# Graph network on one core: node work between attention layers as one grouped program, with the layer's bias in the table rows and the next layer's weights built during the edge stage

## The chip, the cores and the metric

One core of a Trainium2 chip runs the whole program in one launch. The metric is the device time of that launch in microseconds. Engines are called by their names in the profile: PE is TensorE (PEld its weight loads), DVE is VectorE, ACT is ScalarE, POOL is GpSimd, SP is SyncE; a q behind a name is the engine's own queue.

## The reference, cut to what matters

Four graph layers follow each other on 3125 nodes of 128 features and 53125 edges (sorted by destination, self-loops included); behind each stand a residual and a normalisation over features. The first block holds three attention convolutions (l0a, l0b, l0c), the second two (l1a, l1b). The edges of the three carry a further self-loop (the "own edge" of the code). One convolution and the first block are:

```
h = (x @ W).reshape(N, H, C)
al_s = (h * a_src).sum(-1)
al_d = (h * a_dst).sum(-1)
e = leaky_relu(al_s[src] + al_d[dst], 0.2)
ex = exp(e - m[dst])                      # m: maximum per destination
alpha = ex / (denom[dst] + 1e-16)         # denom: sum per destination
out = segment_sum(alpha[:, :, None] * h[src], dst) + b

h = elu(gat_conv(x, W0, as0, ad0, b0))    # l0a: 128 -> 4 heads x 64
h = elu(gat_conv(h, W1, as1, ad1, b1))    # l0b: 256 -> 4 heads x 64
out = gat_conv(h, W2, as2, ad2, b2)       # l0c: 256 -> 1 head x 128
```

l1a and l1b have 128 inputs and 4 heads of 32, with relu between them; there a node without edges counts too. Two further graph layers, of another kind, follow.

## The kernel before, in words

Nodes lie in 25 blocks of 128 (`NB`), block by block in the free dimension of three tiles: `X` (the features), `Z` (264 columns a block: the projected rows) and `acc` (264 columns: the sums over edges). `Y`, the input of the next layer, lies in the memory of the ring into which edges are gathered. A first stage (`setup`) sorts the edges into 440 tiles of 128 (24 chunks, mostly of 20 tiles).

Each attention layer is an edge stage (`gat_edges`) with node work ahead of it. In the edge stage POOL issues one indirect DMA for each tile (L854) that fetches 128 rows of the layer's table from device memory into the ring of three chunks; PE, DVE and ACT turn a chunk into softmax weights, and PE adds each tile into its block by a one-hot product (L1006), which DVE adds to `acc` (L910). The first edge stage (`build=True`) also makes masks and one-hots that the later ones read back; there SP first reads `meta`, the indices that the gathers need (L829). In the others SP's first transfer is `ODT` (L844).

The node work is a row of separate programs. Each `nc.Block()` ends when all engines have met, so the next one starts after the last of them. Between l0a and l0b they are:

- `own_factors` (L1500): the own edge's share and the sums' share, `f1` and `f2`.
- `elu_out` (L1529): in five chunks of five blocks, POOL multiplies `Z` by `f2` (L1546) and adds the bias (L1549), DVE multiplies `acc` by `f1` (L1559), adds the two (L1561) and closes the elu (L1556), ACT does relu and exp (L1572, L1574).
- `gat_layer` (L1450): `loads_of` brings weights, two attention vectors and the bias (SP, 4 DMAs, L1398); `weights` folds the vectors into `WA` on DVE (L1465 to L1469); `node_matmul` (L511) goes over 25 blocks: DVE copies a block and takes `less` off (L526), PE transposes it (L541), ACT evacuates (L560), PE multiplies by `WA` (L551), DVE evacuates into `Z` (L568); `tables` computes the own logit, clears `acc` (L1480) and splits the destination terms in three (L1484 to L1488); `store_table` writes the table in one DMA and waits for it (L1411 is the line in the profile).

For l0c the same programs run with 130 output columns in place of 264. For l1a, `last_out` and `add_norm` stand ahead of `gat_layer`; for l1b, `relu_out` (L1630, built on `heads_out`, L1493).

The order on each queue is the order of the code; there is no scheduler. Engines wait for each other through counting semaphores; `link` makes DVE wait for its own last instruction.

## Time and profile before

| what | value |
|---|---|
| device time, median of 3 runs | 5826.71 us (5821.5 to 5828.23) |
| the profiled execution: its own device time | 5810.84 us |
| its span, first to last instruction | 5809.1 us |
| mean granted TensorE clock | 0.652 of full speed |
| busy share of the span: PE, DVE, ACT, POOL | 58%, 59%, 32%, 61% |
| data moved | 492.40 MB, 85 GB/s on average |

The span begins with the first instruction and ends with the last; the device time has 1.7 us more around it. A busy share is an average over setup, seven edge stages and the node work between them, so what an edit is worth is read from the timeline of its own stage. The granted clock is 1.00 at the full 2.4 GHz and 0.50 at 1.2 GHz; values between are a mix of the two.

### The profile page before, as it was taken

What the parts mean: (1) busy time and instruction counts of PE and PEld (TensorE: products, weight loads), DVE (VectorE), ACT (ScalarE), POOL (GpSimd) and SP (SyncE); (2) the same over time, 40 slices, a digit from 0 to 9 for tenths busy, and PEclk for the clock granted to TensorE, in tenths of its full rate; (3) what the DMA queues carried; (4) which work ended last, traced back from release to release, by engine and by line L of the source; (5) the groups of instructions that cost most, each with busy time, mean ns of one, the idle gap of its engine ahead of it and who ended that gap; (6) DMA issues with size and microseconds to landing.
All of it is one profiled execution on the core that took longest, in us unless ns stands there. A gap on an engine that the chain in (4) does not pass through costs nothing. (4 is left out here: it accounts for less than half of the span.)

```text
span 5809.1 us, 77012 instructions
## 1 busy us (share of the span) xinstructions
PE 3364.0 (58%) x19314; PEld 2715.4 (47%) x19314; DVE 3420.7 (59%) x11138; ACT 1873.5 (32%) x4993; POOL 3558.5 (61%) x3547
## 2 busy tenths in 40 slices
PE   5877447776277773566626665466633677624443
PEld 5777335554255552444525554355532555523333
DVE  8766457777566665445554545354474787753334
ACT  1222157785133442343414443244421222110000
POOL 0777567772477762777627774677704777227773
PEclk9887667887667776555655555555556655655555
DMA  5333254442244441222312222322212333211112
GB/s 226 112 105 105 63 124 122 125 120 45 69 121 121 122 101 28 75 80 80 55 48 80 75 81 40 84 75 81 74 17 85 126 127 119 55 28 53 53 53 39
DMA packets 297195, 492.40 MB, mean 85 GB/s; under 512 B 117381, under 2 KB 202706, under 8 KB 291523
## 3 DMA queue, kind: packets, MB, share of 16 engines
q0 software_dynamic: 125952, 291.63, 19.8%
q1 hardware_dynamic: 170819, 195.85, 10.7%
q8 instruction: 177, 2.90, 0.2%
q14 instruction: 247, 2.02, 0.1%
HBM read 398.47 MB, written 88.83 MB: 84 GB/s over the span
## 5 line engine op out<-in xcount | busy, mean ns | idle before, releaser
L1006 PE MATMUL bank<-ring,O 128*128 128x264 f32 (+2 forms) x4400 | 1346.0, 463 | 468.2 <-DVE acc L910 444.2
L910 DVE TENSOR_TENSOR acc<-acc,bank 128x264 f32 (+2 forms) x2200 | 758.6, 345 | 1137.9 <-PE bank L1006 895.6
L1006 PEld LDWEIGHTS bank<-ring,O 128*128 128x128 f32 x4400 | 985.4, 282 | 740.4 <-DVE acc L910 585.6
L1052 ACT ACTIVATE Otmp<-iota_f,meta 128x128 bf16<-128x128 f32 x2200 | 694.3, 386 | 0.0
L1169 POOL DMA_INDIRECT ring<-table_l,meta x440 | 423.5, 962 | 357.0 <-POOLq L1404 193.9
L1348 POOL DMA_INDIRECT ring<-table_l,meta x440 | 415.5, 944 | 315.8 <-ACTq L1341 182.0
L854 POOL DMA_INDIRECT ring<-table_l0a,meta x440 | 469.4, 1067 | 222.0 <-issue 123.9
L854 POOL DMA_INDIRECT ring<-table_l1a,meta x440 | 435.9, 991 | 255.7 <-POOLq L1411 121.9
L854 POOL DMA_INDIRECT ring<-table_l0b,meta x440 | 463.7, 1054 | 209.8 <-issue 120.0
L854 POOL DMA_INDIRECT ring<-table_l1b,meta x440 | 434.0, 986 | 224.0 <-issue 120.7
L259 POOL DMA_INDIRECT sorted_edges<-rec,dest x416 | 406.0, 976 | 261.9 <-DVE dest L334 135.4
L854 POOL DMA_INDIRECT ring<-table_l0c,meta x440 | 429.3, 976 | 195.4 <-issue 119.8
L899 DVE TENSOR_TENSOR ring<-ring 128x512 f32<-128x512 f32 (+1 forms) x550 | 490.9, 893 | 49.6 <-ACT ring L1079 43.6
L995 PE MATMUL bank<-ident,adE 128*80 128x128 f32 (+3 forms) x720 | 179.9, 422 | 520.0 <-ACT asE L1071 497.2
L1389 PE MATMUL bank<-ring,O 128*128 128x128 f32 x880 | 239.3, 434 | 333.8 <-DMA ring<-table_l,meta 306.2
L1056 ACT ACTIVATE O<-Otmp,ones 128x512 f32<-128x512 bf16 x550 | 396.7, 721 | 22.3 <-PE bank L1006 4.5
L995 PEld LDWEIGHTS bank<-ident,adE 128*80 128x80 f32 (+3 forms) x720 | 127.6, 215 | 534.9 <-issue 496.9
L1389 PEld LDWEIGHTS bank<-ring,O 128*128 128x128 f32 x880 | 193.9, 290 | 379.1 <-DMA ring<-table_l,meta 312.8
L560 ACT ACTIVATE ring<-bank 128x128 f32<-128x128 f32 (+1 forms) x275 | 81.3, 298 | 881.7 <-PE bank L541 881.7
L732 ACT ACTIVATE cdT<-bank 80x2 f32<-80x2 f32 (+3 forms) x144 | 23.8, 165 | 1059.7 <-PE bank L725 1059.7
L1284 PE MATMUL bank<-ring,O 128*128 128x129 f32 x880 | 238.0, 427 | 163.0 <-DVE acc L1223 77.2
L1377 DVE TENSOR_TENSOR acc<-acc,bank 128x128 f32 x440 | 125.3, 285 | 351.1 <-PE bank L1389 292.1
(295 smaller groups left out, 7020.6 us busy)
## 6 DMA issues: line engine op xcount, KB each, us to landing
ODT<-dst_onehots SPq DMA_DIRECT2D x105, 640.0 KB, 3.9
sorted_edges<-padt SPq DMA_DIRECT2D x20, 1452.0 KB, 30.4
ring<-sorted_edges SPq DMA_DIRECT2D x21, 1320.0 KB, 6.1
evr<-in_edge_attr SPq DMA_DIRECT2D x51, 512.0 KB
ring<-table_l,meta POOLq DMA_INDIRECT x880
dst_onehots<-ODT SPq DMA_DIRECT2D x21, 640.0 KB, 3.7
ring<-table_l0a,meta POOLq DMA_INDIRECT x440
ring<-table_l0b,meta POOLq DMA_INDIRECT x440
```

Of the source, the lines that this page charges most:

```text
L259: g.indirect_dma_start(out=rec_d[:, :], out_offset=bass.IndirectOffsetOnAxis(ap=dest[:, c:c + 1], axis=0), in_=rec[k % 3][:, i, :], in_off ...
L854: g.indirect_dma_start(out=ring[:, slot(c, i), 0:RW], out_offset=None, in_=table, in_offset=bass.IndirectOffsetOnAxis(ap=meta[:, T0[c] + i ...
L899: v.tensor_tensor(x[:, :, :, 0:C], x[:, :, :, 0:C], x[:, :, :, C:W1].to_broadcast([P, 4, Hn, C]), ALU.mult).then_inc(hx_done.h, 1)
L910: v.tensor_tensor(a, a, psS[t % 3][:, 0:WS], ALU.add).then_inc(ac_done.h, 1)
L995: pe.matmul(psZ[0:R, 0:P], adE[c % 2][:, q, 0:R], ident[:, :], start=(q == 0), stop=False)
L1006: pe.matmul(psS[t % 3][:, 0:WS], O[gq % 3][:, i % 4, :], ring[:, slot(c, i), 0:WS], start=True, stop=True).then_inc(sg_done.h, 1)
L1052: ins = a.activation(tmp[:, i, :], iota_f[:, :], ACT.Abs, scale=-1.0, bias=e_ld[:, t + i:t + i + 1])
L1056: a.activation(O[gq % 3][:, :, :], tmp[:, :, :], ACT.Relu, scale=-1.0, bias=ones[:, 0:1]).then_inc(o_done.h, 1)
L1169: g.indirect_dma_start(out=G2[:, gslot(c, i), :], out_offset=None, in_=table, in_offset=bass.IndirectOffsetOnAxis(ap=meta[:, T0[c] + i, 0: ...
L1284: pe.matmul(psS[t % 3][:, 0:D + 1], O[t // 4 % 3][:, i % 4, :], R2[:, slot(c, i), 0:D + 1], start=True, stop=True).then_inc(sg_done.h, 1)
L1348: g.indirect_dma_start(out=ring[:, slot(c, i), 0:D], out_offset=None, in_=table, in_offset=bass.IndirectOffsetOnAxis(ap=meta[:, T0[c] + i, ...
L1389: pe.matmul(psS[t % 3][:, 0:D], O[t // 4 % 3][:, i % 4, :], ring[:, slot(c, i), 0:D], start=True, stop=True).then_inc(sg_done.h, 1)
```

## The change

Five programs take the place of `gat_layer` and of the programs ahead of it: `first_table` (l0a), `elu_table` (l0b, l0c), `plain_table` (l1a), `relu_table` (l1b); `own_factors`, `last_out`, `add_norm` and the edge stages stay. In each, all engines work in one block over groups of five blocks (`GB5`), through four pairs of PSUM banks:

- PE transposes a block straight from its source (`turn`), ACT evacuates (`keep`, with relu built in for l1b), PE multiplies (`multiply`, two blocks behind `turn`), DVE evacuates (`store`). PE waits for a group's rows (`rows_ready`) ahead of that group's first transpose.
- In `elu_table` DVE does all of the merge, also what POOL did. POOL has no part in node work any more.
- SP sends each group's rows of the table as soon as they are stored (`send_table`), and waits once for all five.
- ACT clears `acc`, always all 264 columns, group by group (`clear_acc`).
- The bias of the l0 layers is added to the table rows by `store` (minus 1 for l0a and l0b, so that the elu's input arrives as value minus 1 and `less` is gone). For l1a and l1b it is added behind the sums as before; it comes by a `loads_of` of one DMA, between table and edge stage.
- The next layer's weights are loaded by SP at the start of the edge stage ahead of it, before SP's first transfer there, and `prepare` builds `WA` and the bias row on DVE in the middle of that stage (chunk 12 of 24, last group). For l0a both stand in `first_table`.
- Five constants move into the setup's own memory; one small constant is added.

Cut to its core:

```diff
+            prep_from = loads_before(following)
             with nc.Block() as block:
                 @block.sync
                 def _(sp):
+                    if following:
+                        following.load(sp)
...
+                            if following and c == NCH // 2 and q == n - 1:
+                                v.wait_ge(s_prep, prep_from)
+                                following.prepare(v)
...
-        def gat_layer(name, src, K, W, a_s, a_d, b, C, Hn, own_edge=False, less=0.0, build=False):
...
+        class GatWeights:
+            def load(self, sp):
+                HC = self.HC
+                sp.dma_start(brow[:, 1, 0:HC], rows(self.a_s.rearrange("h c -> (h c)"))).then_inc(s_prep, 16)
+                sp.dma_start(brow[:, 2, 0:HC], rows(self.a_d.rearrange("h c -> (h c)"))).then_inc(s_prep, 16)
+                for k in range(self.kt):
+                    sp.dma_start(self.raw(k), self.W[k * P:(k + 1) * P, :]).then_inc(s_prep, 16)
+                if self.shift is not None:
+                    sp.dma_start(brow[:, 0, 0:HC], rows(self.b)).then_inc(s_prep, 16)
+            def prepare(self, v):
...
+                for k in range(self.kt):
+                    own = WA[:, k, 0:RW].rearrange("p (h c) -> p h c", h=Hn)
+                    link(v, v.tensor_copy(own[:, :, 0:C], hc(self.raw(k))))
+                    link(v, v.tensor_tensor(tmp, self.raw(k), brow[:, 1, 0:HC], ALU.mult))
+                    link(v, v.reduce_sum(own[:, :, C], hc(tmp), AX.X))
+                    link(v, v.tensor_tensor(tmp, self.raw(k), brow[:, 2, 0:HC], ALU.mult))
+                    link(v, v.reduce_sum(WA[:, k, RW:RW + Hn], hc(tmp), AX.X))
+                if self.shift is not None:
+                    link(v, v.memset(bias_row, 0.0))
+                    link(v, v.tensor_scalar(bias_row[:, 0:RW].rearrange("p (h c) -> p h c", h=Hn)[:, :, 0:C], hc(brow[:, 0, 0:HC]),
+                                            self.shift, None, ALU.add))
...
+            def multiply_all(self, pe, ready):
+                for b in range(NB + 2):
+                    if b < NB:
+                        if ready and b % GB5 == 0:
+                            pe.wait_ge(rows_ready.h, rows_ready.at(b // GB5))
+                        self.turn(pe, b)
+                    if b >= 2:
+                        self.multiply(pe, b - 2)
+
+        def send_table(sp, table, cols):
+            for g in range(NG5):
+                sp.wait_ge(stored.h, stored.at((g + 1) * GB5 - 1))
+                sp.dma_start(table[g * GB5 * P:(g + 1) * GB5 * P, :].rearrange("(b p) c -> p b c", p=P),
+                             Z[:, part5(g), 0:cols]).then_inc(s_table, 16)
+            table_count[0] += 16 * NG5
+            sp.wait_ge(s_table, table_count[0])
+
+        def clear_acc(a, g):
+            a.activation(acc[:, part5(g), :], ones[:, 0:1].unsqueeze(1).to_broadcast([P, GB5, 264]), ACT.Copy, scale=0.0)
...
+        def elu_table(w):
...
+                    def merge(g):
+                        b = part5(g)
+                        z = z4[:, b, :, 0:64]
+                        v.tensor_tensor(Y4[:, b], a4[:, b, :, 0:64], bc(f1[:, b, :], 3, 64), ALU.mult)
+                        link(v, v.tensor_tensor(z, z, bc(f2[:, b, :], 3, 64), ALU.mult))
+                        v.tensor_tensor(Y4[:, b], Y4[:, b], z, ALU.add).then_inc(s_lin.h, 1)
...
+                    merge(0)
+                    merge(1)
+                    elu(0)
+                    for g in range(NG5):
+                        if g + 2 < NG5:
+                            merge(g + 2)
+                        if g + 1 < NG5:
+                            elu(g + 1)
+                        for b in range(g * GB5, (g + 1) * GB5):
+                            pr.store(v, b, bias_row[:, 0:w.cols])
+                    split_terms(v, w, True)
...
+                    negative_exp(0)
+                    negative_exp(1)
+                    for g in range(NG5):
+                        for b in range(g * GB5, (g + 1) * GB5):
+                            pr.keep(a, b)
+                        clear_acc(a, g)
+                        if g + 2 < NG5:
+                            negative_exp(g + 2)
...
-            link(v, v.tensor_tensor(Yl, Yl, row(0, D), ALU.add))
...
+        gat_edges(first_table(W0a), 64, 4, True, True, W0b)
+        gat_edges(elu_table(W0b), 64, 4, True, False, W0c)
+        gat_edges(elu_table(W0c), 128, 1, True, False, W1a)
...
+        table1a = plain_table(W1a, X)
+        loads_of([(brow[:, 0, 0:D], rows(T["L1_gnn_b0"]))])
+        gat_edges(table1a, 32, 4, False, False, W1b)
+        table1b = relu_table(W1b, 32, 4)
```

What stands on two engines now, at the places of which the prediction speaks. First DVE in the node work between l0a and l0b, before (L1559 and L1561 merge, L1556 closes the elu; "ring" is `Y`; the names in brackets are what each waits for):

```order
3241 L1559 TENSOR_TENSOR ring<-acc,small 128x1280
3242 L1561 TENSOR_TENSOR ring<-ring,Z 128x1280 [waits chunk_own_with_bias,vector_step]
3243 L1559 TENSOR_TENSOR ring<-acc,small 128x1280
3244 L1561 TENSOR_TENSOR ring<-ring,Z 128x1280 [waits chunk_own_with_bias,vector_step]
3245 L1556 SCALAR_TENSOR_TENSOR ring<-ring,Z 128x1280 [waits chunk_exp]
```

and now (L1684 to L1686 merge, L1691 closes the elu, L1553 stores a block of the projection):

```order
3208 L1684 TENSOR_TENSOR ring<-acc,small 128x1280
3209 L1685 TENSOR_TENSOR Z<-Z,small 128x5x4x64
3210 L1686 TENSOR_TENSOR ring<-ring,Z 128x1280 [waits vector_step]
3211 L1691 SCALAR_TENSOR_TENSOR ring<-ring,Z 128x1280 [waits rows_exp]
3212 L1684 TENSOR_TENSOR ring<-acc,small 128x1280
3213 L1685 TENSOR_TENSOR Z<-Z,small 128x5x4x64
3214 L1686 TENSOR_TENSOR ring<-ring,Z 128x1280 [waits vector_step]
3215 L1691 SCALAR_TENSOR_TENSOR ring<-ring,Z 128x1280 [waits rows_exp]
3216 L1553 TENSOR_TENSOR Z<-bank,brow 128x264 [waits block_multiplied] x5
```

The wait for POOL's part has gone, POOL's multiplication has come to DVE, and the projection's stores stand between the groups. Second, PE in the same program, at the second group's first transpose (L1528 transposes, L1543 multiplies):

```order
5201 L1528 MATMUL bank<-ident,ring 128x128 [waits block_kept]
5202 L1528 MATMUL bank<-ident,ring 128x128
5203 L1543 MATMUL bank<-WA,ring 128x264 [waits block_kept]
5204 L1543 MATMUL bank<-WA,ring 128x264
5205 L1528 MATMUL bank<-ident,ring 128x128 [waits block_kept,node_rows_ready]
5206 L1528 MATMUL bank<-ident,ring 128x128
5207 L1543 MATMUL bank<-WA,ring 128x264 [waits block_kept]
5208 L1543 MATMUL bank<-WA,ring 128x264
```

The wait for the next group's rows stands ahead of the products of the last two blocks of the group before. Third, DVE in the edge stage l0a, behind the fourth add (L915) of chunk 12's last group, where before the masks (now L876) followed the copy L869 directly:

```order
2356 L915 TENSOR_TENSOR acc<-acc,bank 128x264
2357 L869 COPY ld<-meta 128x80 [waits ld_lines_ready,meta_in2]
2358 L1498 COPY WA<-brow 128x4x64 [waits next_weights_loaded]
2359 L1499 TENSOR_TENSOR small<-brow 128x256 [waits vector_step]
2360 L1500 TENSOR_REDUCE WA<-small 128x4 [waits vector_step]
2361 L1501 TENSOR_TENSOR small<-brow 128x256 [waits vector_step]
2362 L1502 TENSOR_REDUCE WA<-small 128x4 [waits vector_step]
2363 L1498 COPY WA<-wrow 128x4x64 [waits vector_step]
...
2368 L1504 MEMSET brow 128x264 [waits vector_step]
2369 L1505 TENSOR_SCALAR brow<-brow 128x4x64 [waits vector_step]
2370 L876 COPY neT<-bank 80x128 [waits ld_lines_ready,vector_step]
```

Twelve linked instructions now stand in that queue ahead of the masks.

## Rows read from the trace of the kernel before

**Rows 1.** Page part 5: the gathers of two layers; columns as the text above says.
```profile
L854 POOL DMA_INDIRECT ring<-table_l0a,meta x440 | 469.4, 1067 | 222.0 <-issue 123.9
...
L854 POOL DMA_INDIRECT ring<-table_l0c,meta x440 | 429.3, 976 | 195.4 <-issue 119.8
```

**Rows 2.** Waits of ScalarE, edge stages l0a, l0b: total us, times, longest.
```profile
ACT asE L1071 <- DMA ring<-table_l0a,meta: 6.8, 2, 4.1
...
ACT asE L1071 <- DMA ring<-table_l0b,meta: 41.6, 20, 14.3
```

**Rows 3.** Timeline between edge stages l0a and l0b: start us, us, engine, line, operation.
```profile
1449.35 3.67 DVE L1559 TENSOR_TENSOR ring<-acc,small 128x1280 f32<-128x1280 f32 x1 [0.56 <-PEq L577]
...
1488.24 1.49 DVE L1559 TENSOR_TENSOR ring<-acc,small 128x1280 f32<-128x1280 f32 x1
...
1492.59 1.27 ACT L1574 ACTIVATE Z<-Z 128x1280 f32<-128x1280 f32 x1
...
1501.57 0.29 DVE L1465 COPY WA<-ring 128x256 f32<-128x256 f32 x1 [6.12 <-PEq L1396]
...
1505.44 0.42 DVE L1469 TENSOR_REDUCE WA<-ring 128x4 f32<-128x256 f32 x1
...
1540.11 5.56 DVE L1480 MEMSET acc<- 128x6600 f32 x1 [1.44 <-issue]
...
1559.34 24.01 SPq L844 DMA_DIRECT2D ODT<-dst_onehots  x4
```

**Rows 4.** Timeline: ends of the other four node stages, and the bias add of l0c.
```profile
706.27 0.69 PE L541 MATMUL bank<-ident,ring 128*128 128x128 f32 x2 [74.97 <-DVE ring L526]
...
749.14 8.12 SPq L829 DMA_DIRECT2D meta<-sorted_edges  x6
...
2217.19 3.67 DVE L1559 TENSOR_TENSOR ring<-acc,small 128x1280 f32<-128x1280 f32 x1 [0.55 <-PEq L577]
...
2312.74 4.57 SPq L844 DMA_DIRECT2D ODT<-dst_onehots  x3
...
2931.77 3.49 DVE L1624 TENSOR_TENSOR ring<-ring,brow 128x3200 f32<-128x3200 f32 x1
...
2959.31 0.33 SPq L119 DMA_DIRECT2D ring<-in_L_gnn_W  x1
...
2997.77 4.37 SPq L844 DMA_DIRECT2D ODT<-dst_onehots  x3
...
3609.09 0.34 DVE L1423 TENSOR_SCALAR small<-acc 128x100 f32<-128x100 f32 x1 [0.32 <-PEq L822]
...
3657.63 4.22 SPq L844 DMA_DIRECT2D ODT<-dst_onehots  x3
```

**Rows 5.** Timeline: TensorE and a store in the projection of l0b.
```profile
1507.91 2.13 PE L551 MATMUL bank<-WA,ring 128*128 128x264 f32 x4
...
1517.52 1.06 PE L551 MATMUL bank<-WA,ring 128*128 128x264 f32 x4
...
1518.61 0.43 DVE L568 TENSOR_SCALAR Z<-bank 128x264 f32<-128x264 f32 x1 [0.48 <-PE bank L551]
...
1518.63 1.06 PE L551 MATMUL bank<-WA,ring 128*128 128x264 f32 x4
```

**Rows 6.** Windows of that projection: busy us and count per engine, granted clock, DMA.
```profile
1506.00:1510.00 4.00, 3.20 (x9) 2.29 (x10) 0.79 (x3) 0.77 (x2) 0.00 (x0) 0.50 0.02 4
...
1514.00:1518.00 4.00, 4.00 (x24) 3.40 (x23) 2.40 (x8) 1.44 (x4) 0.00 (x0) 1.00 0.00 0
```

**Rows 7.** Windows in the edge stage l0b, same columns.
```profile
1768.00:1770.00 2.00, 0.88 (x6) 0.50 (x7) 1.58 (x4) 0.00 (x0) 1.70 (x2) 1.00 0.23 67
...
1772.00:1774.00 2.00, 0.68 (x2) 0.00 (x0) 1.90 (x6) 0.00 (x0) 1.39 (x3) 0.50 0.38 98
```

**Rows 8.** Waits of SyncE over the whole span: total us, times, longest.
```profile
SPq L1411 <- DMA table_l0b<-Z: 11.0, 1, 11.0
...
SPq L1396 <- DMA ring<-in_L_gnn_W: 1.4, 1, 1.4
```

More of the change, by code:

```diff
@@ new lines, in plain_table, with _ @@
+        def plain_table(w, src):
+            table = table_of(w)
+            pr = Projection(src, D, WA, w.cols)
+            with nc.Block() as block:
+                @block.sync
+                def _(sp):
+                    send_table(sp, table, w.RW)
+                @block.vector
+                def _(v):
+                    for b in range(NB):
+                        pr.store(v, b)
+                    split_terms(v, w, False)
+                @block.tensor
+                def _(pe):
+                    pr.multiply_all(pe, False)
+                @block.scalar
+                def _(a):
+                    for b in range(NB):
+                        pr.keep(a, b)
+                    for g in range(NG5):
+                        clear_acc(a, g)
+            return table
```

258 lines of the change are left out of this document (173 added, 85 removed).

## The prediction

> **What bounds the kernel now.** I first read the page's busy shares and its 40 slices: no engine is near full over the span, so stages have to be read one by one. Then the page's costliest groups. A layer's 440 gathers cost POOL 0.98 to 1.07 us each, with 0.3 us of issue between two [rows 1]; the reader sees a queue that hardly rests, some 590 us of a stage. Then the waits of ScalarE, by which one tells whether the arithmetic of an edge stage waits for gathers: 6.8 us in all in l0a, 41.6 us in l0b [rows 2]. So l0a's pace is set by the arithmetic, and the other stages have slack in each chunk. Last the timelines of the node work, where POOL gathers nothing. From the first merge to SP's first transfer of the next edge stage it is 1559.34 - 1449.35 = 110.0 us for l0b [rows 3]; the same [rows 4] gives 95.6 for l0c (from 2217.19), 38.5 for l1a (from 2959.31, the weights' load) and 48.5 for l1b (from 3609.09); l0a has 42.9 from its first transpose (706.27) to its `meta` transfer. These 335 us, with the load ahead of l0a, are what the change rewrites. In them the programs stand one after the other.
>
> **The change part by part.** All durations are from the profiled execution (5810.84 us), and the sum is made against that.
>
> *The l0b node work.* A merge on DVE took 3.67 us while POOL worked on the same tile, and 1.49 us when POOL had finished [rows 3]. Now POOL has no part: a merge of a group is 3 x 1.49 = 4.5, the elu's last step 1.5 by the same row, its relu and exp on ACT 2 x 1.27 and hidden behind the next merge. From the start the first group's rows are ready at 4.5 + 4.5 + 1.5 = 10.5 and the second's at 16.5. Then come five stores of 0.43 [rows 5]. The last two blocks of a group are multiplied only after the next group's rows are ready, so a group's stores last two TensorE blocks, one store and about 0.1 of hand-over. A block costs 1.11 us at the high clock (1518.63 - 1517.52) and 2.13 at the low one [rows 5]; the windows give the clocks [rows 6], 0.50 in the first window and 1.00 later. Stores: 2.8 or 4.9 us.
>
> Which clock? A group keeps TensorE busy for 5.6 us at the high level, and DVE's round is 6.0 + 2.8 = 8.8, so TensorE idles some 3 us in each. In the edge stage the clock was 1.00 in a window with 0.88 of 2 us busy and 0.50 four microseconds on [rows 7]; at the projection's start it took more than 4 us of work to rise [rows 6]. I take it that each group starts at the low level, two blocks long: 4.9. The Trainium skill ("TensorE: Matmul & The Clock Gate", the section "Why this matters for your kernels") shows a loop in which VectorE copies results out of PSUM between tiles as one that keeps the clock up. The edge stage l0b, where TensorE waits for VectorE's adds and loses the clock [rows 7], does not bear that out; by that rule the sum below would be 15 us lower.
>
> The third group's stores then end at 16.5 + 3 x 4.9 + 2 x 6.0 = 43.2, the last elu at 44.7. TensorE has got its fourth group at 38.3 and needs 2 x 2.13 + 3 x 1.11 = 7.6, to 45.9; behind it lie five transposes and seven products, 7 x 1.11 less two blocks' transposes (0.2 each), 7.4, and one store: 53.8. The last send: the whole table had a wait of 11.0 us [rows 8]. A fifth of the bytes costs no less than 2.2 and no more than 11.0; with the 1.4 that a small load waited [rows 8] I take 3.6, plus 0.4 to issue and 0.5 for the engines to meet: 58.3. That is 110.0 - 58.3 = 51.7 less. At the high level throughout the same steps give 52.1, 57.9 less. The clearing of `acc` (5.56 on DVE [rows 3], now five times 1.27 x 1320 / 1280 = 1.31 on ACT) is covered by DVE's rounds here. The splitting of the destination terms, some 2 us, lies beside the last send.
>
> *l0c.* Merges as above; a block of 130 columns in place of 264 I put at 0.66 high and 1.3 low, an estimate from the l0b block [rows 5] (half of the products, the whole of the transposes). Stores then last 1.7 or 3.0 and the rounds are DVE's. Low: fourth group at 34.5, its blocks done at 41, the rest 7, a store 0.3, a last send of half the bytes with its issue 2.9, meeting 0.5: 51.7, so 95.6 - 51.7 = 43.9 less. High: 43.2, 52.4 less.
>
> *l0a.* The first transpose stays where it was: two small instructions for the bias row cost what a meeting of the engines cost. Six blocks at the low clock (half of 2.13 each) and 19 at 0.6 (half of 1.11, and waits), 17.8. Then ACT is last: five clears behind its last evacuation, 6.6 and 0.5, at about 730.6 in place of 749.14: 18.5 less. Given back: five weight DMAs stand ahead of `meta` on SP, and the gathers behind `meta` wait; 0.4 each, 2.0. And `prepare` for l0b, 1505.86 - 1501.57 = 4.3 [rows 3] and 0.6 for the bias row, stands in DVE's queue in the one edge stage without slack; adds, masks and so PE behind it wait: 4.9. Net 11.6 less.
>
> In the other edge stages `prepare` (at most 3.3, half the elements) has l0b's 41.6 us of slack or more as cover and the weight DMAs, up to 2 us, delay `ODT`, which is needed only beside the first chunk's eight gathers (10 us): nothing; without that cover 6.5 us in all.
>
> *l1a.* The bias add of l0c, 3.49 [rows 4], falls away. The projection needs about 12.5 (eight blocks low, 17 at 0.38), then ACT's clears 6.6, meeting 0.5; a single load costs a wait of 1.4 [rows 8], issue and meeting 0.9: 21.9 in place of 38.5. Together 20.1 less.
>
> *l1b.* Denominators 1.2, then five groups of two half-size merges (1.45) and five stores (0.3): 16.2 on DVE, some 2 us of waiting while TensorE is at the low clock, last send 2.9, meeting 0.5, the bias load 2.3: 23.9 in place of 48.5, so 24.6, of which I take 24.
>
> The constants' move and the added one lie in setup, beside work that does not end it: 0. **Sum:** 51.7 + 43.9 + 11.6 + 20.1 + 24 = 151. The profiled execution comes to 5660; it lies 15.9 below the median of the runs, so the median comes to 5826.7 - 151 = 5676.
>
> **The rivals.**
> - *The clock stays high* in the merged programs: 6.2 + 8.5 = 15 less, 5661. For it: TensorE has over half of each round; against it [rows 7]. The Trainium skill's page named above stands on its side.
> - *The clock stays low* throughout, because no group's work lasts long enough. l0b is then TensorE's: 10.5 + 25 x 2.13 + 5 = 69, 11 worse; l0a 9, l1a 6, l1b 4, l0c 1 worse: 5707. Against it: [rows 6], where steady work raised it.
> - *The edge stages pay* for what was moved into them: 6.5 us where I assumed cover, and some 4 in l0a, where TensorE drops to the low clock while `prepare` holds DVE: 5686. For it: no slack in l0a [rows 2].
> - *Slower: the gathers' pace.* If every gather of the five edge stages ran 151 / 2200 = 69 ns longer than now, the gain would be gone; with the 91 ns by which l0a's gathers exceed l0c's [rows 1], 200 us, it would be 5876. The mechanism would be tables written in five pieces, or the shifted ring, from which POOL's transfers run slower. Against it: rows, strides and indices of a gather are unchanged. It decides only above 69 ns.
>
> That the change doesn't do what it says, the instruction order excludes: sends, merges and `prepare` stand where the text has them.
>
> **How the numbers follow.** Forecast 0.55, clock high 0.18, clock low 0.12, edge stages pay 0.12, gathers slower 0.03. Within 0.2% (12 us, about what runs of this kernel can tell apart) of no change lies none of the first four, and a stretch of the last: faster 0.96, same 0.01, slower 0.03. The range takes in both clock cases, and at either end some microseconds for the last sends (2.2 to 11.0) and for ACT's clears: 5652 to 5708.
>
> **What would show it.** DVE's merges at 1.49 throughout, with POOL idle; 8.8 to 11 us from one `rows_ready` to the next in l0b; the clock at 0.50 in the first microseconds of each group; about 58 us from first merge to `ODT` in l0b and 52 in l0c; in l0a some 5 us of DVE's `prepare` with PE idle beside it; ACT's clears as the last work of l0a's and l1a's tables. I am wrong if an edge stage's length changes by more than 6 us, if sends queue behind one another, or if merges take over 2 us.

## The result and the profile after

The changed kernel takes 5653.8 us (median of 4 runs, 5639.44 to 5655.17), the kernel before 5826.09 us beside it (4 runs, 5821.5 to 5828.23): a ratio of 0.97, 95% interval 0.9683 to 0.9717, 172 us less. Forecast were 5676 us, 151 less. The profiled executions differ by 171.4 us (5810.84 and 5639.44).

I cut both traces at the same events. An edge stage l0a begins with SyncE's first transfer in it, the others with their first gather, and each ends with DVE's first operation on its sums; in l0b and l0c it ends with the first merge. Node work is what lies between; l0a's begins with TensorE's first transpose. The last column is the changed kernel profiled once more, in the experiments below.

| stretch, us | before | after | less | forecast less | after, again |
|---|---|---|---|---|---|
| node work l0a | 42.9 | 21.0 | 21.9 | 18.5 | 22.6 |
| edge stage l0a | 700.2 | 710.8 | -10.6 | -6.9 | 713.4 |
| node work l0b | 110.6 | 52.5 | 58.2 | 51.7 | 53.6 |
| edge stage l0b | 657.2 | 654.8 | 2.4 | 0 | 657.3 |
| node work l0c | 96.2 | 46.0 | 50.2 | 43.9 | 45.4 |
| edge stage l0c | 604.6 | 603.1 | 1.5 | 0 | 602.0 |
| node work l1a, with l0c's last merge and norm | 80.5 | 58.2 | 22.3 | 20.1 | 58.4 |
| edge stage l1a | 610.7 | 612.1 | -1.5 | 0 | 607.2 |
| node work l1b | 49.2 | 24.6 | 24.6 | 24 | 25.3 |
| edge stage l1b | 608.0 | 607.2 | 0.8 | 0 | 608.6 |
| all ahead and behind | 2249.1 | 2247.4 | 1.7 | 0 | |

The gain is where the forecast put it. Node work gave 19 us more than its terms (177.2 in place of 158.2), 12.8 of it in l0b and l0c. The rows behind the table are these, from the timeline of the changed kernel; their start times bound the stretches, as those of [rows 3] and [rows 4] and the first gathers do for before. The first gather of l0b before is this row (the others start at 2313.39, 2998.41 and 3658.27, the sums of l0c and l1b at 2917.96 and 4266.26):

```profile
1559.98 0.99 POOL L854 DMA_INDIRECT ring<-table_l0b,meta  x1 [76.05 <-POOLq L1411]
```

And after:

```profile
706.53 0.90 PE L1528 MATMUL bank<-ident,X 128*128 128x128 f32 x3 [73.88 <-DVEq L1610]
721.19 6.05 ACT L1574 ACTIVATE acc<-ones 128x1320 f32<-128x1320 f32 x5
727.50 0.35 SPq L1482 DMA_DIRECT2D brow<-in_L_gnn_as  x1
...
729.78 5.19 SPq L834 DMA_DIRECT2D meta<-sorted_edges  x4
734.13 1.00 POOL L859 DMA_INDIRECT ring<-table_l0a,meta  x1 [50.49 <-DMA meta<-sorted_edges]
...
1438.30 1.49 DVE L1684 TENSOR_TENSOR ring<-acc,small 128x1280 f32<-128x1280 f32 x1 [0.55 <-PEq L578]
...
1490.75 0.94 POOL L859 DMA_INDIRECT ring<-table_l0b,meta  x1 [128.17 <-POOLq L1674]
...
2145.57 1.49 DVE L1684 TENSOR_TENSOR ring<-acc,small 128x1280 f32<-128x1280 f32 x1 [0.54 <-PEq L578]
...
2191.57 0.94 POOL L859 DMA_INDIRECT ring<-table_l0c,meta  x1 [102.31 <-POOLq L1674]
...
2794.67 0.18 DVE L1645 TENSOR_SCALAR small<-acc 128x25 f32<-128x25 f32 x1 [0.33 <-PEq L825]
...
2852.83 0.94 POOL L859 DMA_INDIRECT ring<-table_l1a,meta  x1 [99.15 <-POOLq L1404]
...
3464.96 0.34 DVE L1431 TENSOR_SCALAR small<-acc 128x100 f32<-128x100 f32 x1 [0.33 <-PEq L825]
...
3489.59 0.94 POOL L859 DMA_INDIRECT ring<-table_l1b,meta  x1 [65.98 <-POOLq L1404]
```

Merges take 1.49 us from the first to the last now that POOL is idle, as forecast from [rows 3]. The next rows, of DVE and TensorE in the node work l0b, show one round, the second: the third group's rows are ready at 1463.66, then come five stores (of the group before: three results are there already, for the last two DVE waits for TensorE), then the next merge.

```profile
1462.18 1.48 DVE L1691 SCALAR_TENSOR_TENSOR ring<-ring,Z 128x1280 f32<-128x1280 f32 x1
1463.59 1.10 DVE L1553 TENSOR_TENSOR Z<-bank,brow 128x264 f32<-128x264 f32 x3
...
1465.09 0.43 DVE L1553 TENSOR_TENSOR Z<-bank,brow 128x264 f32<-128x264 f32 x1 [0.40 <-PE bank L1543]
...
1466.20 0.43 DVE L1553 TENSOR_TENSOR Z<-bank,brow 128x264 f32<-128x264 f32 x1 [0.68 <-PE bank L1543]
...
1466.55 1.48 DVE L1684 TENSOR_TENSOR ring<-acc,small 128x1280 f32<-128x1280 f32 x1
```

TensorE's next group, the fourth, starts like this:

```profile
1472.42 0.44 PE L1528 MATMUL bank<-ident,ring 128*128 128x128 f32 x2 [2.92 <-DVE ring L1691]
```

The stores last from 1463.59 to the merge at 1466.55, 2.96 us, in this round and in the next; in the first round 3.76 (1454.10 to 1457.86). From one close of the elu to the next it is 9.5 us in the first round and 8.7 in the second. TensorE idles 2.92 us and does its next transposes at the high level's pace. The windows of the same stretch (columns as in [rows 6]; the granted clock is third from the end) say so too:

```profile
1448.00:1452.00 4.00, 3.47 (x11) 2.55 (x11) 3.96 (x4) 2.54 (x5) 0.00 (x0) 0.50 0.02 4
1452.00:1456.00 4.00, 4.00 (x19) 3.33 (x18) 3.29 (x5) 2.00 (x4) 0.00 (x0) 0.78 0.00 0
1456.00:1460.00 4.00, 2.84 (x16) 2.17 (x15) 2.93 (x4) 3.31 (x5) 0.00 (x0) 1.00 0.28 97
...
1468.00:1472.00 4.00, 1.50 (x8) 0.93 (x6) 3.96 (x4) 2.58 (x3) 0.00 (x0) 1.00 0.38 131
```

Only the first group starts at 1.2 GHz; even the window in which TensorE worked 1.50 of 4 us shows 1.00, the 2.4 GHz level. In l0c the windows of 4 us from 2156 on go 0.50, 0.96, 1.00, 0.82, 0.76, 0.67, 0.90. There the third and the fourth group begin at the high level's pace (0.44 us for two transposes) and the clock falls within their first two blocks (0.63 us), behind idle stretches that are shorter than l0b's 2.92:

```profile
2169.18 0.44 PE L1528 MATMUL bank<-ident,ring 128*128 128x128 f32 x2 [2.34 <-DVE ring L1691]
...
2170.59 0.63 PE L1528 MATMUL bank<-ident,ring 128*128 128x128 f32 x2
...
2176.91 0.44 PE L1528 MATMUL bank<-ident,ring 128*128 128x128 f32 x2 [2.51 <-DVE ring L1691]
```

What SyncE waited for at each table's end (total, times, longest), to be held against 11.0 in [rows 8]:

```profile
SPq L1674 <- DMA table_l0b<-Z: 3.3, 1, 3.3
SPq L1674 <- DMA table_l0c<-Z: 3.2, 1, 3.2
SPq L1600 <- DMA table_l0a<-Z: 3.1, 1, 3.1
SPq L1735 <- DMA table_l1b<-Z: 2.5, 1, 2.5
SPq L1774 <- DMA table_l1a<-Z: 2.4, 1, 2.4
```

Gathers keep their pace [rows 1]. The page has for the first and the third layer:

```profile
L859 POOL DMA_INDIRECT ring<-table_l0a,meta x440 | 472.2, 1073 | 206.7 <-issue 124.6
...
L859 POOL DMA_INDIRECT ring<-table_l0c,meta x440 | 428.3, 973 | 236.1 <-issue 118.2
```

ScalarE's waits for gathers are those of before as well, 6.9 us in l0a and 37.3 in l0b, against [rows 2]. In l0a `prepare` stands in DVE's queue from 1141.77 to 1147.07, 5.3 us, and TensorE's logits wait for the masks behind it:

```profile
1141.77 0.29 DVE L1498 COPY WA<-brow 128x256 f32<-128x256 f32 x1
...
1146.69 0.38 DVE L1505 TENSOR_SCALAR brow<-brow 128x256 f32<-128x256 f32 x1
...
1151.05 1.54 PE L1003 MATMUL bank<-ident,adE 128*80 128x128 f32 x6 [5.75 <-DVEq L899]
```

### The profile page after: what moved, and what is told of

Same layout as the page of the kernel before. It is cut to its first block and busy times, and to the rows that moved or that the text cites. A ratio compares the mean times of both kernels' runs of the same rounds, so it can differ in the third digit from the quotient of the medians.

```text
span 5637.7 us, 76560 instructions
## 1 busy us (share of the span) xinstructions
PE 3361.1 (60%) x19314; PEld 2727.3 (48%) x19314; DVE 3346.1 (59%) x11030; ACT 1899.2 (34%) x5018; POOL 3493.4 (62%) x3528
## 3 DMA queue, kind: packets, MB, share of 16 engines
q0 software_dynamic: 125952, 291.63, 21.9%
## 5 line engine op out<-in xcount | busy, mean ns | idle before, releaser
L915 DVE TENSOR_TENSOR acc<-acc,bank 128x264 f32 (+2 forms) x2200 | 759.5, 345 | 1127.5 <-PE bank L1014 882.7
L1014 PEld LDWEIGHTS bank<-ring,O 128*128 128x128 f32 x4400 | 980.5, 282 | 740.9 <-DVE acc L915 591.8
L859 POOL DMA_INDIRECT ring<-table_l0a,meta x440 | 472.2, 1073 | 206.7 <-issue 124.6
L904 DVE TENSOR_TENSOR ring<-ring 128x512 f32<-128x512 f32 (+1 forms) x550 | 491.3, 893 | 48.6 <-ACT ring L1087 43.3
L1397 PEld LDWEIGHTS bank<-ring,O 128*128 128x128 f32 x880 | 197.7, 296 | 375.9 <-DMA ring<-table_l,meta 313.1
L1292 PEld LDWEIGHTS bank<-ring,O 128*128 128x128 f32 x880 | 193.2, 305 | 190.7 <-DVE acc L1231 97.7
```

The source lines that it names most:

```text
L859: g.indirect_dma_start(out=ring[:, slot(c, i), 0:RW], out_offset=None, in_=table, in_offset=bass.IndirectOffsetOnAxis(ap=meta[:, T0[c] + i ...
L904: v.tensor_tensor(x[:, :, :, 0:C], x[:, :, :, 0:C], x[:, :, :, C:W1].to_broadcast([P, 4, Hn, C]), ALU.mult).then_inc(hx_done.h, 1)
L915: v.tensor_tensor(a, a, psS[t % 3][:, 0:WS], ALU.add).then_inc(ac_done.h, 1)
L1014: pe.matmul(psS[t % 3][:, 0:WS], O[gq % 3][:, i % 4, :], ring[:, slot(c, i), 0:WS], start=True, stop=True).then_inc(sg_done.h, 1)
L1292: pe.matmul(psS[t % 3][:, 0:D + 1], O[t // 4 % 3][:, i % 4, :], R2[:, slot(c, i), 0:D + 1], start=True, stop=True).then_inc(sg_done.h, 1)
L1397: pe.matmul(psS[t % 3][:, 0:D], O[t // 4 % 3][:, i % 4, :], ring[:, slot(c, i), 0:D], start=True, stop=True).then_inc(sg_done.h, 1)
```

## The experiments

The theory after these traces: node work is DVE's rounds, and TensorE's clock mostly stays up between groups; the price that the forecast put on a low start is right, but in l0b its condition holds for the first group alone. Rivals are named with each run. Each edit is made to the changed kernel. Ratios are to the kernel before, run beside each; the changed kernel's own ratio is 0.97, and 0.9712 in e11. Over the profiles in which a stretch was not touched, node work l0b took 52.2 to 53.6 us, l0c 45.4 to 47.3, edge stage l0b 654 to 663.

**e1: TensorE's idle stretch twice as long.**

```diff
-                        v.tensor_tensor(Y4[:, b], a4[:, b, :, 0:64], bc(f1[:, b, :], 3, 64), ALU.mult)
+                        for again in range(3 if g >= 2 else 1):
+                            link(v, v.tensor_tensor(Y4[:, b], a4[:, b, :, 0:64], bc(f1[:, b, :], 3, 64), ALU.mult))
```

> In elu_table the first multiplication of the merges of groups 2 to 4 is done three times instead of once (it writes the same values), in l0b and in l0c: DVE has 2 x 1.5 us more in three rounds of each layer, and TensorE's idle stretch between groups, 2.9 us in the changed kernel's l0b, grows to about 5.9. Theory: DVE sets the rounds, and TensorE's clock stayed at 1.00 over the short idle. Then 18 us are added (2 layers x 3 rounds x 3.0), and whatever a group that now starts at 0.50 costs on top shows in its five stores (2.96 us now at 1.00): with the 3.76 us of the first group, which starts at 0.50, 0.8 us a round in l0b, 18 to 21 us in all. The prediction's price (a low start lengthens the stores by 2.1 us in l0b, 1.3 in l0c) gives 18 + 10 = 28. Rival, TensorE or ScalarE sets the rounds and DVE has room in them: under 9 us.

Measured: 5676.37 us, ratio 0.9758 (0.9742 to 0.9774). Node work l0b 64.7, l0c 58.4, together 24.6 longer than after: DVE's 18 and 6.6 on top, of which longer stores are 5.7. The rival (under 9) falls. DVE, TensorE and a window of l0b:

```profile
1469.70 1.11 DVE L1553 TENSOR_TENSOR Z<-bank,brow 128x264 f32<-128x264 f32 x3
1472.33 0.43 DVE L1553 TENSOR_TENSOR Z<-bank,brow 128x264 f32<-128x264 f32 x1 [1.52 <-PE bank L1543]
1474.08 0.43 DVE L1553 TENSOR_TENSOR Z<-bank,brow 128x264 f32<-128x264 f32 x1 [1.32 <-PE bank L1543]
```

```profile
1469.84 0.69 PE L1528 MATMUL bank<-ident,ring 128*128 128x128 f32 x2 [6.10 <-DVE ring L1692]
```

```profile
1468.00:1470.00 2.00, 0.16 (x1) 0.16 (x2) 2.00 (x3) 1.55 (x2) 0.00 (x0) 0.50 0.00 0
```

After 6.10 us of idling the group starts at 0.50, and the stores last from 1469.70 to the merge at 1474.43, 4.73 us, in two rounds of l0b (2.96 at the high level); in three of l0c 3.2 (1.95 at the high level). That is the price of the forecast (4.9 against 2.8, and 3.0 against 1.7), to a few tenths; my theory's 0.8 was too small. So the size of the step was right, and it is the condition that did not come about in that profile of the changed kernel: DVE sets the rounds, and with 2.9 us between groups TensorE kept the clock in l0b.

**e2: fillers while TensorE waits.**

```diff
+                            if fill and b == 0:
+                                pe.wait_ge(s_lin.h, s_lin.at(0))
+                            if fill and b >= 4:
+                                pe.wait_ge(kept.h, kept.at(b - 4))
+                            for again in range(fill[min(b // GB5, len(fill) - 1)]) if fill else ():
+                                pe.transpose(bank[b % 4][:, 0:P], ident[:, :], ident[:, :])
                             pe.wait_ge(rows_ready.h, rows_ready.at(b // GB5))
```

> In elu_table TensorE does transposes of the constant identity, whose results are overwritten, while it waits for a group's rows (12 ahead of the first group, 10 ahead of the next three, 2 ahead of the last). Theory: in l0b only the first group started at the low clock, so its five stores go from 3.76 to about 2.96 us and nothing else changes there, 0.8 us; in l0c, where the granted clock was 0.67 to 0.82 in the middle, the stores go from 2.0 to 2.9 us back to 1.7 to 2.0, 1 to 3 us in all. Together 2 to 4 us faster than the changed kernel. The prediction's price of a low start (2.1 us in l0b, 1.3 in l0c) would make it 2.1 + 4 x 1.3 = 7. Rival, the clock has nothing to do with the lengths of the stores: 0, or some tenths slower where a filler is still running when rows are ready.

Measured: 5657.22 us, 0.9722 (0.9706 to 0.9738); node work l0b 54.9, l0c 49.0, longer than after by 2.4 and 3.0, not shorter. The twelve fillers took 2.82 us and ended 2.91 us ahead of the first group. TensorE's rows and a window of the group's start:

```profile
1447.33 2.82 PE L1565 MATMUL bank<-ident 128*128 128x128 f32 x12 [10.03 <-DVE ring L1692]
1453.06 0.88 PE L1528 MATMUL bank<-ident,ring 128*128 128x128 f32 x6 [2.91 <-DVE ring L1697]
```

```profile
1454.00:1458.00 4.00, 3.37 (x9) 2.64 (x10) 3.96 (x4) 1.52 (x5) 0.00 (x0) 0.50 0.00 0
```

In the window before, 1450 to 1454 us, the clock had risen to 0.93, and the first six transposes were still fast (0.88 us, where six at the low level took 1.54 in the changed kernel); in the window above it was back at 0.50. So the run missed its aim; what it shows is one more group at the low level, with 6.1 us of stores, some of it the next fillers'.

**e10: fillers that reach from group to group.** The counts of e2 are raised to 32 ahead of the first group, 22 in l0b and 34 in l0c ahead of the next three.

> The fillers again, enough of them to reach from one group's last block to the next group's first (the short ones ended 2.9 us ahead of the first group, which then still started at 0.50). Theory: with the clock at 1.00 from the first group on, its stores take 2.8 to 3 us in l0b (3.76 without fillers) and some 2.0 in every group of l0c: l0b 51.5 from first merge to first gather in place of 52.4, l0c 43.5 to 45 in place of 46.0, 2 to 3.5 us faster than the changed kernel. Rival, fillers that still run when rows are ready cost what the clock gains: no change, or slower.

Measured: 5651.81 us, 0.9708 (0.9694 to 0.9723); node work l0b 53.3, l0c 46.4, as without fillers (expected were 51.5 and 43.5 to 45). The clock was 1.00 in every window from the first group on in both layers, and l0c's stores took 1.9 us in the rounds without overrun; in l0b the rounds in which the clock had been up anyway stayed at 8.7. In one round of l0b and two of l0c fillers still ran when rows were ready, and DVE waited 1.5 to 1.8 us. The rival held: what is left of the low clock is worth no more than the fillers cost.

**e3: weights for l0b loaded and built in its node work.**

```diff
+                    if late:
+                        w.load(sp)
                     send_table(sp, table, w.RW)
...
+                    if late:
+                        v.wait_ge(s_prep, mark)
+                        w.prepare(v)
                     elu(0)
...
-        gat_edges(first_table(W0a), 64, 4, True, True, W0b)
+        gat_edges(first_table(W0a), 64, 4, True, True)
```

> The weights for l0b are loaded and built in elu_table for l0b (loaded at its start, built on DVE ahead of the close of the first group), not in edge stage l0a; the other layers stay as changed. Theory: edge stage l0a, first gather to first merge, goes from 704.2 us back to about 698 (the 5.3 us of prepare on DVE and the wait behind it are gone), its meta transfer comes some 2 us sooner, and the node work of l0b, first merge to first gather, grows from 52.4 by the 5.3 us of DVE's work to about 58; in all 2 to 3.5 us faster than the changed kernel. Rival, prepare is hidden in edge stage l0a and the 6.4 us come from something else there: the edge stage stays at 704 and the kernel is 3.5 us slower than the changed one.

`prepare` overwrites the own factors of the merge here, so the values of l0b and all behind it differ; the instructions are the same. Measured: 5646.91 us, 0.9708 (0.9691 to 0.9724). Node work l0b 58.1, the 5.3 of `prepare` and a little. From SyncE's first transfer to the first merge edge stage l0a takes 704.0 in place of 710.8 and 713.4; 4.1 of that lie ahead of the first gather, as SyncE's and POOL's rows show:

```profile
727.16 8.21 SPq L834 DMA_DIRECT2D meta<-sorted_edges  x6
```

```profile
729.69 1.00 POOL L859 DMA_INDIRECT ring<-table_l0a,meta  x1 [45.97 <-DMA meta<-sorted_edges]
```

2.5 us from first transfer to first gather; with the five loads ahead it is 6.6 (727.50 to 734.13 after). The rest, 2.7 and 5.5 against the two profiles of the changed kernel, is `prepare`; against all profiles that keep it whole it is 1.7 to 6.7, so its size is known only roughly. The stages moved as the theory had it (701.5 from first gather to first merge, where about 698 was expected); the 2 to 3.5 us for the whole kernel the ratios can't show. The 3.8 us between 704.0 and before's 700.2 I can't place; it is one profile against one. They come with a lower granted clock over the stretch from first gather to first merge: 0.77 before, with TensorE busy for 480.7 us, and 0.75 in e3, with 489.8. As e3 has no `prepare` there, `prepare` can hardly be the cause; whether the change is, stays open.

**e8: the same loads behind the first transfers.**

```diff
-                    if following:
-                        following.load(sp)
...
                         for c in range(6):
                             read_meta(c)
+                        if following:
+                            following.load(sp)
...
+                            if c == 2 and following:
+                                following.load(sp)
```

> SP issues the next layer's weight loads behind the first six meta transfers in l0a, and behind two ODT transfers in the other edge stages, not ahead of them. Theory, from the run with the late weights, where the first gather came 4.4 us sooner without the five loads: the first gather of l0a comes at 729.7 in place of 734.1, and the kernel is 4 us faster than the changed one. The prediction's price for the five loads ahead of meta was 2.0 us. Rival, l0a isn't bound by its first gather: the edge stage from first gather on is 4 us longer and nothing is gained.

Measured: 5653.24 us, 0.9702 (0.9685 to 0.9718). First transfer to first gather 2.5 us, to the first merge 708.6 against 709.5 to 714.7 in the profiles that keep the loads first and `prepare` whole: some 3.5 us below the middle of that range, and too little to be seen in the ratio. From first gather on the stage takes 706.1, inside the range of the others (703.2 to 708.2), so the rival falls.

**e4: `prepare` two instructions a chunk.**

```diff
+            prep_steps = following.steps() if following else []
...
-                            if following and c == NCH // 2 and q == n - 1:
-                                v.wait_ge(s_prep, prep_from)
-                                following.prepare(v)
+                            if following and c >= NCH // 2 and q == n - 1:
+                                if c == NCH // 2:
+                                    v.wait_ge(s_prep, prep_from)
+                                for step in prep_steps[2 * (c - NCH // 2):2 * (c - NCH // 2) + 2]:
+                                    link(v, step(v))
```

> prepare is cut into its single instructions: from chunk 12 on two of them a chunk, at the same place (ahead of the masks in l0a), instead of all twelve at once. Theory: in l0a DVE waits 0.6 to 1.5 us in every chunk at this place, for TensorE's lines of e_ld, and two instructions (0.9 us) lie in that wait: edge stage l0a goes from 704.2 us to 698 to 700, 4 to 6 us faster than the changed kernel; the other edge stages don't change. Rival, DVE's work there costs its length wherever it stands, since adds and logits wait for DVE: 704, no change.

Measured: 5650.22 us, 0.971 (0.9694 to 0.9726); edge stage l0a 702.0 from first gather to first merge, against 703.2 to 708.2 with `prepare` whole: less gained than the theory's 698 to 700, and nothing that the ratio shows. The place is the right one, for TensorE's long wait for the masks is gone (waits of TensorE in l0a; the longest, the last number, was 5.8 after):

```profile
PE bank L1006 <- DVEq L900: 21.8, 18, 1.9
```

**e7: `prepare` three times in l0b, l0c and l1a.** The second and third pass read the row of attention weights that the bias row has taken by then, so values differ.

```diff
-                                following.prepare(v)
+                                for again in range(1 if build else 3):
+                                    following.prepare(v)
```

> In the edge stages l0b, l0c and l1a prepare is done three times in place of once (same values): 2 x 3.9 us more of DVE in l0b, 2 x 1.6 in l0c and in l1a, 14 us in all, at one place of each stage. Theory: these stages are POOL's, the gathers go on meanwhile, and nothing changes: stages within the spread that they show anyway (l0b 654 to 663 us in the profiles so far). Rival, edge stages pay for what is moved into them: 14 us slower.

Measured: 5657.88 us, 0.9711 (0.9695 to 0.9728). The three stages took 659.8, 606.3 and 612.5, inside the spread of untouched ones (599 to 608 in l0c, 607 to 613 in l1a). Together they are 1878.6, where nine untouched profiles have 1866 to 1882; with the rival's 14 us on top of their mean it would be 1888. So most of the fourteen us of DVE's work are hidden, and the rival falls; a cost of a few us the spread would hide.

**e5: one table transfer in place of five.**

```diff
-            for g in range(NG5):
-                sp.wait_ge(stored.h, stored.at((g + 1) * GB5 - 1))
...
+            sp.wait_ge(stored.h, stored.at(NB - 1))
+            sp.dma_start(table.rearrange("(b p) c -> p b c", p=P), Z[:, :, 0:cols]).then_inc(s_table, 16)
```

> The table goes out in one transfer behind the last store, as before, in place of five. Theory: the last wait is again 11.0 us in l0a and l0b, 10.5 in l0c, 6.5 in l1a and l1b, in place of 3.3, 3.3, 3.2, 3.1 and 2.5. In l0a ScalarE's clears hide some of it: 722.8 + 0.4 + 11.0 = 734.2 against 727.5, 6.7 us; l0b 7.7, l0c 7.3, l1a 3.4 less 1 that the clears hide, l1b 4.0: about 28 us slower than the changed kernel. Rival, the five smaller transfers spend on queueing what they gain: no change.

Measured: 5691.15 us, 0.9768 (0.9751 to 0.9784), 33 us slower than the changed kernel by the ratio of e11, 40 by its first ratio. SyncE's waits:

```profile
SPq L1598 <- DMA table_l0a<-Z: 11.6, 1, 11.6
SPq L1672 <- DMA table_l0c<-Z: 11.3, 1, 11.3
SPq L1672 <- DMA table_l0b<-Z: 11.0, 1, 11.0
SPq L1733 <- DMA table_l1b<-Z: 7.7, 1, 7.7
```

Node work is longer by 8 to 9 us in l0a, l0b and l0c, by 3 in l1a and by 5 in l1b, 34 in all, a little over the 28 expected. This is the largest single part of the gain that a run has isolated.

**e6: POOL multiplies again.**

```diff
+                @block.gpsimd
+                def _(g):
+                    for i in range(NG5):
+                        z = z4[:, part5(i), :, 0:64]
+                        g.tensor_tensor(z, z, bc(f2[:, part5(i), :], 3, 64), ALU.mult).then_inc(s_own.h, 1)
...
-                        link(v, v.tensor_tensor(z, z, bc(f2[:, b, :], 3, 64), ALU.mult))
+                        v.wait_ge(s_own.h, s_own.at(g))
```

> In elu_table POOL multiplies Z by the own factors again, all five groups one behind the other, and DVE does the other two steps of a merge. Theory: POOL needs about 3.9 us for each group, and as long as it works DVE's steps on rows of this size take 3.67 us [rows 3] in place of 1.49: in those 19.5 us DVE does 5.3 steps where it would do 13.4, loses 11.8 us and saves its five multiplications, 7.3: node work of l0b and l0c 4 to 5 us longer each, the kernel 9 us slower than the changed one. Rival, shared work is a gain: each node work 7 us shorter, the kernel 14 us faster.

Measured: 5665.94 us, 0.9725 (0.9709 to 0.9741); node work l0b 56.7 and l0c 51.2, 4.2 and 5.2 longer than after. Timeline of POOL and DVE:

```profile
1439.13 16.49 POOL L1679 TENSOR_TENSOR Z<-Z,small 128x1280 f32<-128x1280 f32 x5 [74.37 <-POOLq L578]
1439.14 3.67 DVE L1690 TENSOR_TENSOR ring<-acc,small 128x1280 f32<-128x1280 f32 x1 [0.55 <-PEq L578]
...
1456.89 1.48 DVE L1690 TENSOR_TENSOR ring<-acc,small 128x1280 f32<-128x1280 f32 x1
```

As long as POOL works, 16.5 us (3.3 a group, where I expected 3.9), five steps of DVE take 3.5 to 3.7 us each; behind that 1.48. As expected, one engine alone is faster than two.

**e9: clears earlier.** ScalarE clears `acc` ahead of its first evacuation in l0a, and beside the norm in front of l1a.

> ScalarE clears acc in l0a ahead of its first evacuation, while DVE still builds the weights, and for l1a beside the layer norm in front of it. Theory: in l0a the clears ended last (727.24 us), behind them come the last send (stores end 722.8, 0.4 to issue, 3.3 to land: 726.5) and the split of the terms (724.9); in l1a they ended behind the last send by less than 1 us. So about 1 us in each, 2 us faster than the changed kernel. The prediction took the clears for the last work of both, with 6.1 us behind the last evacuation; if nothing else took their place, 3 to 5 us in l0a and 3 in l1a would come back. Rival: 0, the sends end last in both.

Measured: 5646.53 us, 0.9702 (0.9687 to 0.9717), 3 us below e11 on the same chip, which the ratios can't tell apart. In l1a node work is 56.5 (57.8 to 58.7 otherwise, e5 and e12 aside). In l0a SyncE's first transfer of the edge stage comes 1.9 us behind the last step of the split terms, 2.6 us otherwise: 0.7 us, since the last send ends nearly as late as the clears did. That is below the spread of the whole node work l0a, 21.0 to 22.6 (21.8 here).

**e11: the changed kernel again.**

> The changed kernel once more, on the chip of the three runs beside it, for the spread of a stage from one profile to the next. Theory: node work within 1 us of the first profile (52.4, 46.0, 24.6), edge stage l0a 703 to 708 us from first gather to first merge, and l0b anywhere from 654 to 663, so that the 3.5 us by which the edge stages l0b to l1b were shorter in the first profile are spread and no gain of the change; ratio 0.968 to 0.972. Rival, the shorter edge stages belong to the change: l0b again within 1 us of 654.8.

Measured: 5649.46 us, 0.9712 (0.9698 to 0.9725); its stretches stand in the table. Node work is within 1.1 us in l0b to l1b and 1.6 longer in l0a; edge stage l0b is 657.3, the length of before, so its shorter length in the first profile is spread. Edge stage l1a was 5 us shorter this time, by the same spread. In the node work l0b the clock did fall this time, in the same program and behind the same idle stretch of 2.92 us, some 1.3 us into the fourth group:

```profile
1475.85 0.44 PE L1528 MATMUL bank<-ident,ring 128*128 128x128 f32 x2 [2.92 <-DVE ring L1691]
...
1477.28 1.97 PE L1543 MATMUL bank<-WA,ring 128*128 128x264 f32 x4
```

```profile
1478.00:1480.00 2.00, 2.00 (x7) 1.48 (x7) 0.71 (x2) 0.28 (x1) 0.00 (x0) 0.50 0.00 0
```

The stores of that round took 3.93 us in place of 2.96, 1 us more. Of the other runs that leave that round alone, e3, e4, e5 and e9 had it at 3.92 to 4.19 us, e7, e8 and e12 at 2.96 or 2.97. So that the clock stayed up throughout l0b in the first profile was in part luck, worth about 1 us.

**e12: four edits together**, e4, e8, e9, and the biases of l1a and l1b loaded with the weights.

```diff
+                else:
+                    sp.dma_start(brow[:, 0, self.at:self.at + HC], rows(self.b)).then_inc(s_prep, 16)
...
-        loads_of([(brow[:, 0, 0:D], rows(T["L1_gnn_b0"]))])
...
-        loads_of([(brow[:, 0, 0:D], rows(T["L1_gnn_b1"]))])
```

> The changed kernel with four edits: prepare cut into its instructions, two a chunk, in DVE's wait ahead of the masks; the next layer's loads behind the first meta (or ODT) transfers; the clears as in the run on them; and the biases of l1a and l1b loaded with the weights into two halves of one row, so that the two loads between table and edge stage go. Theory, from the single runs and the trace: 3.6 + 3.5 us in l0a, 2 for the clears, 2 x 3.3 us for the two loads (2848.84 to 2852.19 and 3485.70 to 3488.95): about 15 us faster than the changed kernel, ratio near 0.967. Rival, l0a takes back what its parts gained, and the loads only move a wait: 5 us or less.

Measured: 5635.2 us (5632.24 to 5639.58), 0.9685 (0.9672 to 0.9699), 14.3 us below e11; all five of its runs lie below all five of e11. Edge stage l0a takes 707.9 from first transfer to first merge (713.4 in e11), node work l1a 53.4 (58.4) and l1b 21.8 (25.3). The edits of l0a give 5.5 together, less than 3.5 and 3.5 alone, as far as the stage's spread of 5 us lets one say so. The theory had about 15; the rival (5 or less) falls. This version beats both kernels.

## Why the prediction was right and wrong

- **What bounds it**, right: the gain lies in the node work, and edge stages kept their length but for l0a. There the change, 10.6 us, is over the 6 that I had named as a sign of being wrong; my own terms, 2.0 and 4.9, were over it already. The rival of slower gathers is excluded by the page's rows (1073 and 973 ns against [rows 1]).
- **l0b**, mis-sized: 58.2 in place of 51.7. Merges (1.49), the sum of a round's steps (5.7 for 6.0) and the last send (3.3 to wait, where I took 3.6) came out nearly as written. That the 3.67 us of [rows 3] come from work on the same tile was misread: that step writes the ring from `acc` and `small`, and POOL worked on `Z` with `small`; that POOL works at all is what e6 shows to cost it. The step that failed is "I take it that each group starts at the low level, two blocks long: 4.9". The stores took 3.76 us once and then 2.96, with the granted clock at 1.00, and the groups behind them ran at 1.00 too: some 3 us less in the two rounds ahead of the fourth group and 2 in the work behind its start, together 5 of the 6.5. By the high clock I had 57.9. e1 shows that the step's price was right (4.73) where a group does start low. I had judged the condition by an edge stage [rows 7], a stretch with another pattern of work and waiting, and not by the program's own idle time, which I had worked out as some 3 us. The Trainium skill ("TensorE: Matmul & The Clock Gate", the section "Why this matters for your kernels") has VectorE's copies between dense work as harmless to the clock, and idle gaps between bursts as what loses it. The trace agrees with the first in l0b (2.92 us idle, 1.00) and e1 with the second (6.10 us idle, 0.50); in e11 the clock fell in that same place of l0b, so the first does not hold there each time. My sum by that rule, 15 us lower than the forecast, was the better one.
- **l0c**, the same step and a sum that did not follow it: 50.2, between my 43.9 (low) and 52.4 (high). Two rounds of 7.7 us with stores of the high level's length (1.94 and 2.00), then one with stores of 2.9 us at a granted clock of 0.67 to 0.76. My low sum took all five blocks of the fourth group at the low level (34.5 to 41) and 7 for the rest. With two low blocks a group, as in l0b, the two are 4.6 and 4.2, the end 47.0 and the gain 48.6, so 4.7 of the 6.3 us by which l0c beat its term are this sum; the forecast would have been 156 less. Measured from the fourth group's first transpose to the last store: 10.0, where I had 13.8 and by that rule 9.1.
- **l0a**, net right (11.3 for 11.6) by luck, in parts wrong: table 21.9 instead of 18.5, mainly because TensorE was at the low level for 3 us and not for six blocks (the window from 706 to 709 us shows 0.50, the next 0.89) and a block then took 0.56 us for my 0.6; the clears took 6.05 for my 6.6. My own terms add up to 731.2 and not to 730.6. The five loads ahead of `meta` cost 4.1, not 2.0: I had counted 0.4 us of issue each, and not that `meta` then lands later, 4.4 us behind its issue where it was 2.4. `prepare`: 4.9 forecast, 5.3 long, and 2.7 to 5.5 on the path by e3. Given back in the edge stage in all: 10.6 and 13.2 in two profiles, against 6.9. Of that some 4 stay unexplained; they come with a lower clock in that stage (e3). The rival of the edge stages had 4 more for l0a too, but laid them to `prepare`, which e3, one profile without it, speaks against.
- **l1a, l1b**, right: 22.3 against 20.1, and 24.6 against 24. ScalarE's clears were the last work in l0a and l1a, as written, but by 0.7 and 1.7 us alone (e9).
- **Costs put at nothing** in l0b to l1a: e7 shows the cover for `prepare`, with 14 us more under it, to within a few us. The loads ahead of `ODT` only e8 moved; l0b, l0c and l1a kept their length with it (656.4, 606.9 and 612.8).
- **The sum.** Of the 20 us between 151 and 171, l0b and l0c carry 12.8, the node work of l0a, l1a and l1b 6.2, the edge stages l0b to l1b with the ends 4.9, and edge stage l0a takes 3.7 back. The 4.9 are spread of single profiles: these stretches together take 4722 to 4743 us in the nine profiles that left edge stage l0b untouched, with before's 4729.6 among them. The 12.8 e11 nearly repeats (57.1 and 50.9 less, 12.4 over the forecast).

So the rival "the clock stays high", 5661 us, came nearest, though even it holds only in part: in l0c, and in e11 in l0b, the clock fell between groups. The result lies at the low end of the range.

## What to carry to other kernels

Price a clock drop where it would happen: work out how long TensorE idles in the new program itself, and look for a stretch of the trace with that pattern of work and idling, before taking the low level for granted; where it is near the edge, reckon with either level, for it can change from one profile to the next (e11). Split a table's store by the groups in which it is produced: the wait at its end is then that of the last fifth. Where a stage waits for its first transfer, as l0a does for `meta`, what is moved in front of it is paid twice, in issue and in later landing, even if nobody waits for the moved thing itself; put it behind.

## What the runs showed of the hardware

- Neither the length of an idle stretch nor the work ahead of it alone decides TensorE's level: in one and the same place of l0b, behind the same group and 2.92 us idle, the clock stayed at 1.00 in one profile and fell to 0.50 some 1.3 us later in another (after, e11). In l0c it fell behind 2.34 and 2.51 us (after). What else decides it no run here shows.
- Transposes of a constant raise the clock too: it went from 0.50 to 1.00 while 32 of them ran, in 5.24 us, behind 10 us in which TensorE idled (e10).
- One program's edge stage l0b took 654 to 663 us in nine profiles that left it untouched (gathers' mean 1050 to 1067 ns); a term of a few us in such a stage is not seen in a single pair of profiles.
